# Three score banks, shared projection banks, weight splitting on GpSimd, and a new order of the work

**Profile.** The page is one execution under the profiler, slowest core; times in us unless marked ns, Lnnn a source line. Parts: engine busy times, 40 slices in busy tenths (PEclk is TensorE's granted clock), DMA queues, the critical chain, the costliest instruction groups (busy, mean ns, idle before and its releaser), DMA issues.

```text
span 172.3 us, 3591 instructions; the slowest of 8 cores (170.4 to 172.3 us)
## 1 busy us (share of the span) xinstructions
PE 163.9 (95%) x1172; PEld 128.7 (75%) x1172; DVE 138.5 (80%) x407; ACT 99.6 (58%) x210; POOL 77.2 (45%) x98
## 2 busy tenths in 40 slices
PE   7999998999999999999999988999999999999980
PEld 6865676455645556546779987998899999999960
DVE  2366879887779789877548898879997999989984
ACT  2168757875576658787797746484544334343420
POOL 8365798998959997667000342200120380000000
PEclk9999889999999999999999999999999999999998
DMA  5899995000000000000000000000000000000100
GB/s 113 227 329 306 319 326 212 0 6 0 4 0 0 0 4 0 0 4 0 2 4 0 2 0 4 0 0 0 4 2 0 0 4 0 0 8 0 34 0 30
DMA packets 4320, 8.37 MB, mean 49 GB/s; under 512 B 823, under 2 KB 3406, under 8 KB 3918
## 3 DMA queue, kind: packets, MB, share of 16 engines
q1 hardware_dynamic: 3742, 7.89, 14.8%
q10 hardware_dynamic: 560, 0.25, 0.5%
HBM read 7.88 MB, written 0.26 MB: 47 GB/s over the span
## 4 chain that ended last, share of the span: by engine, by line
PE 79%; DVE 13%; issue 3%; POOL 2%; ACT 0%; DVEq 0%; POOLq 0%
PE bank L510 10%; PE bank L522 9%; PE bank L492 9%; PE bank L734 7%; PE bank L620 4%; PE bank L453 4%; PE bank L458 4%; PE bank L719 4%; PE bank L721 4%; PE bank L720 4%; PE bank L462 3%; PE bank L469 3%; DVE acc L1172 2%; DVE acc L1318 2%; POOL rstd L1420 2%
## 5 line engine op out<-in xcount | busy, mean ns | idle before, releaser
L1053 DVE TENSOR_REDUCE nm<-bank 128x1 f32<-128x512 f32 x64 | 42.0, 686 | 8.3 <-PE bank L492 8.1
L844 ACT ACTIVATE probs<-bank 128x512 f32<-128x512 f32 x44 | 25.1, 598 | 10.4 <-PE bank L510 10.3
L939 ACT ACTIVATE gel<-bank,vec 128x256 f32<-128x256 f32 x34 | 16.2, 475 | 25.4 <-PE bank L721 24.6
L510 PE MATMUL bank<-qx,ks 128*128 128x512 f32 x64 | 29.6, 475 | 0.0
L492 PE MATMUL bank<-ks,qm 128*128 128x512 f32 x64 | 28.9, 462 | 0.5 <-DVE nm L1053 0.5
L1418 POOL TENSOR_SCALAR rstd<-mv 128x2 f32<-128x2 f32 x6 | 1.4, 232 | 40.4 <-DVE mv L1029 40.4
L734 PE MATMUL bank<-fc,a 128*128 128x128 f32 x120 | 18.6, 278 | 0.8 <-DVE acc L1318 0.5
L1318 DVE SCALAR_TENSOR_TENSOR acc<-bank,comb_all,acc 128x128 f32<-128x128 f32 x60 | 18.1, 343 | 0.3 <-PE bank L734 0.2
L620 PE MATMUL bank<-w,hz 128*128 128x128 f32 x128 | 17.2, 279 | 0.3 <-ACT hz L897 0.3
L1300 DVE SCALAR_TENSOR_TENSOR a<-bank,vec,gel 128x256 f32<-128x256 f32 x34 | 16.3, 479 | 1.4 <-issue 1.2
L492 PEld LDWEIGHTS bank<-ks,qm 128*128 128x128 f32 x64 | 12.4, 194 | 6.5 <-DVE nm L1053 1.9
(11 more groups left out here) (244 smaller groups left out, 390.9 us busy)
## 6 DMA issues: line engine op xcount, KB each, us to landing
w<-in_w SPq DMA_DIRECT2D x2, 1024.0 KB, 10.0
fc<-in_fc SPq DMA_DIRECT2D x1, 1920.0 KB, 16.4
fc<-in_fc SPq DMA_DIRECT2D x1, 960.0 KB, 18.9
rows<-in_rows SPq DMA_DIRECT2D x1, 512.0 KB
w_dt<-in_w_dt SPq DMA_DIRECT2D x1, 256.0 KB, 4.7
sfc<-in_sfc SPq DMA_DIRECT2D x1, 256.0 KB, 10.4
out<-x_all SPq DMA_DIRECT2D x2, 128.0 KB, 2.0
w_in<-in_w_in SPq DMA_DIRECT2D x1, 192.0 KB, 4.4
```

The source lines that it names most:

```text
L510: pe.matmul(ps_t[j % 2][:], ks[:, g, kt * P:(kt + 1) * P], qx[:, n % 2, 2 * rp:2 * rp + 2, :], start=True, stop=True).then_inc(t_made, 1)
L844: a.activation(prob(j), ps_t[j % 2][:], ACT.Exp, scale=SCALE).then_inc(exp_done, 1)
L939: a.activation(gel[:, k % RING, :], ps_g[k % RING][:, 0:SH], ACT.Gelu, bias=bias).then_inc(gelu_done, 1)
L1053: v.tensor_reduce(nm[:, n % 2, t, r:r + 1], ps_m[i % 2][:], AX, ALU.max, negate=True).then_inc(s_read, 1)
```

**Starting point.**

| | before |
|---|---|
| time, median of 3 (lowest to highest) | 173.97 us (173.96 to 174.62) |
| span of the profiled execution, slowest core | 172.3 us (cores 170.4 to 172.3) |
| TensorE (PE) busy | 163.9 us, 95% |
| TensorE weight loads (PEld) busy | 128.7 us, 75% |
| VectorE (DVE) busy | 138.5 us, 80% |
| ScalarE (ACT) busy | 99.6 us, 58% |
| GpSimd (POOL) busy | 77.2 us, 45% |
| chain that ended last | PE 79%, DVE 13%, issue 3%, POOL 2% |

**Reference program.**

```python
# layer 0, per sequence (512 tokens x 128)
h    = ssm(x)  +  mha_16_heads(x)                 # head size 8; softmax over all 512 keys
x1   = layernorm(x + attn_out)
gate = hierarchical softmax over 4 groups x 2 experts, the best one kept
moe  = sum_e gate[t,e] * (relu(x1 @ w1[e] + b1[e]) @ w2[e] + b2[e])      # 8 experts, 128-256-128
x    = layernorm(x1 + moe)
# layer 1
a    = linear_attention(x)                        # 4 heads of 32
gate = softmax(x @ gate_w) , the best 3 of 15
ffn  = sum_e gate[t,e] * geglu_e(x)  +  shared geglu (256 wide)          # 128-2x128-128
```

**Change tried.**

- The maxima get a third bank; the shift transposes share bank "b" and the output transposes share bank "a" with the projections. Bank "c" is now the one of the weighted sums, and layer 1's small products use it.
- Layer 0's experts alternate between two banks for the first product and two for the second, from the first expert on (before, the first four shared one bank for the first product).
- The split of layer 1's gated weights into hi and lo leaves ScalarE and VectorE and goes to GpSimd, the first four pairs once the maxima matmuls are done, the rest once the score matmuls are done. The two experts whose ReLU ran on VectorE go back to ScalarE.
- Every table of steps is new. Maxima, scores, and the parts of a layer 1 unit (up, gelu, mul, down, add) have tables of their own in place of a fixed distance. Of the `fill` matmuls one is left, at step 225.

```diff
-LAG = 16
-EARLY = 4
-RELU_ON_VECTOR = [0, 1]
-WEIGHTED = [[22, 22, 23, 25], [32, 32, 32, 32], [38, 40, 42, 42], [46, 46, 50, 50], [55, 55, 58, 58], [60, 64, 66,
-            66], [70, 71, 74, 74], [81, 88, 88, 88]]
+WEIGHTED = [[33, 39, 46, 50], [64, 69, 79, 83], [90, 91, 92, 104], [111, 112, 123, 143], [153, 154, 155, 166], [171,
+            172, 177, 178], [183, 184, 185, 186], [190, 201, 202, 205]]
-FFN1 = [184, 217]
-UNIT_DOWN = 5
-UNIT_ADD = 6
+FFN1 = {"up": [243, 245, 246, 250, 252, ...
+MAXIMA = [3, 4, 5, 7, 8, 10, 11, 12, 16, 19, 20, 21, 23, 24, 26, 28, 31, 36, 37, 41, 43, 45, 48, 49, 51, 52, 53, 56,
+SCORES = [25, 29, 30, 34, 35, 38, 40, 47, 54, 57, 60, 62, 65, 67, 70, 71, 75, 77, 81, 82, 87, 88, 95, 96, 100, 102,
-FILL = [6, 12, 8, 8, 13, 18, 11, 13, 6, 19]
+FILL = [333, 333, 333, 333, 333, 333, 333, 333, 333, 333, 333, 333, 333, 333, 333, 225, 333, 333, 333, 333, 333, 333,
+        333, 333]
...
-        ps_m, ps_t = bank[0:2], bank[2:4]
-        ps_o, ps_a, ps_b, ps_c = bank[4:8]
+        ps_m, ps_t = bank[0:3], bank[3:5]
+        ps_o, ps_a, ps_b = bank[5:8]
+        ps_c = ps_o
+        ps_up, ps_down = (ps_a, bank[1]), (ps_b, bank[0])
...
-                if i >= 2:
-                    pe.wait_ge(s_read, i - 1)
+                if i >= 3:
+                    pe.wait_ge(s_read, i - 2)
...
-                pe.matmul(ps_m[i % 2][:], q, k, start=True, stop=True).then_inc(s_made, 1)
+                pe.matmul(ps_m[i % 3][:], q, k, start=True, stop=True).then_inc(s_made, 1)
...
-                if s in PARTS_HI[1:]:                                   # ScalarE
-                    i = PARTS_HI.index(s, 1) - 1
-                    act.wait_ge(t_made, ITEMS * NI)
-                    a.copy(fc1_pair_hi(i), fc1_pair(i)).then_inc(fc1_hi, 1)
...
-                    v.tensor_tensor(lo, w, hi.bitcast(F32), ALU.subtract).then_inc(fc1_split, 1)   # VectorE
...
+            def fc1_parts(i):                                           # GpSimd
+
+                pool.wait_ge(w_ffn1, 16 * 4)
+                if i < 4:
+                    pool.wait_ge(s_made, ITEMS * NI)
+                else:
+                    pool.wait_ge(t_made, ITEMS * NI)
+                p.tensor_copy(fc1_pair_hi(i), fc1_pair(fc1, i)).then_inc(fc1_rounded, 1)
+                pool.wait_ge(fc1_rounded, i + 2)
+                p.tensor_tensor(fc1_pair(fc1_lo, i), fc1_pair(fc1, i), fc1_pair_hi(i).bitcast(F32), ALU.subtract).then_inc(fc1_split, 1)
...
+           "pieces6": 31, "scale2": 35, "w1_3": 44, "rstd1_0": 42, "residual0": 45, "pieces7": 37, "rstd1_1": 52,
+           25, "parts0": 36, "parts1": 38, "parts2": 46, "parts3": 47, "parts4": 48, "parts5": 49, "parts6": 50,
+           "parts7": 51}
```

More of the change, by code:

```diff
@@ L64 @@
[L64 to L68, removed]
@@ L80 @@
[L80 to L85, removed]
@@ L86 @@
-FFN1 = [184, 217]
+SHIFT = [18, 42, 59, 76, 99, 116, 135, 160]
+SHIFTED = [17, 44, 57, 75, 102, 116, 135, 154]
+WEIGHTED = [[33, 39, 46, 50], [64, 69, 79, 83], [90, 91, 92, 104], [111, 112, 123, 143], [153, 154, 155, 166], [171,
+            172, 177, 178], [183, 184, 185, 186], [190, 201, 202, 205]]
+OUTPUT = [49, 83, 103, 143, 168, 177, 183, 205]
+TURN = [55, 103, 120, 152, 174, 182, 192, 207]
+WRITTEN = [69, 103, 122, 152, 159, 162, 165, 169]
+AT = {"k1": 2, "k1_hi": 2, "k1_sum": 333, "q1": 6, "q1_hi": 4, "q1_sum": 333, "k2": 13, "k2_hi": 9, "k2_sum": 13,
[3 rows of a table added]
+      "z1_gate": 153, "p": 159, "p_end": 162, "scan": 155, "res": 168, "res_sum": 157, "s_turn": 219, "s_tok": 213,
+      "u0": 9, "u1": 15, "v": 1, "u0_sb": 6, "u1_sb": 11, "v_sb": 1, "k1_whole": 3, "q1_whole": 5, "q0": 0, "q0_hi":
+      0, "q0_sum": 0}
@@ new lines @@
+POST_AT = [{"onT": 156, "on_sb": 150, "proj": 164, "r1": 156, "z": 158, "turn2": 176, "x1": 176, "logits": 181,
+           "group": 161, "gexp": 181, "expert": 163, "eexp": 182, "comb": 164, "cturn": 193, "cT": 191, "bias": 200,
+           "bias_add": 166, "x1_lo": 160}, {"onT": 210, "on_sb": 207, "proj": 212, "r1": 172, "z": 174, "turn2": 217,
+           "x1": 211, "logits": 220, "group": 177, "gexp": 214, "expert": 178, "eexp": 215, "comb": 180, "cturn": 226,
+           "cT": 218, "bias": 228, "bias_add": 183, "x1_lo": 176}]
@@ new lines @@
+UP = [[189, 191, 196, 197, 211, 213, 215, 218], [222, 224, 227, 229, 232, 235, 237, 241]]
+HIDDEN = [[189, 190, 204, 206, 208, 209, 210, 212], [216, 217, 219, 221, 222, 223, 224, 226]]
+DOWN = [[204, 206, 208, 209, 214, 216, 221, 223], [230, 231, 233, 234, 236, 238, 240, 244]]
+SUM = [[167, 168, 170, 171, 173, 175, 179, 181], [186, 187, 190, 192, 193, 195, 197, 202]]
+TAIL_AT = [{"stats2": 182, "z2": 184, "gain": 185, "tanh": 220, "w": 188, "ws": 189, "stats3": 191, "xn1": 194,
[3 rows of a table added]
+GATE1_AT = [{"lsum": 199, "score": 200, "top8": 201, "rep": 203, "mask": 206, "tsum": 210, "comb": 212, "cturn1": 264,
+            "cT1": 242, "bias1": 270, "bias1_sb": 235}, {"lsum": 256, "score": 258, "top8": 260, "rep": 262, "mask":
+            264, "tsum": 266, "comb": 267, "cturn1": 298, "cT1": 289, "bias1": 300, "bias1_sb": 272}]
@@ L105, with __init__ @@
+W1_HI = [151, 159, 162, 166]
+POOL_AT = {"heads0": 1, "heads1": 4, "heads2": 6, "shifted0": 7, "heads3": 9, "shifted1": 14, "shifted2": 17,
[8 rows of a table added]
+POOL_END = 330
 class Uses:
-    def __init__(self, made, read, names):
+    def __init__(self, made, read, uses):
         self.made, self.read = made, read
-        self.at = {n: i for i, n in enumerate(names)}
+        self.at = {n: i for i, (_, n) in enumerate(uses)}
+        self.steps = [s for s, _ in uses]
     def start(self, name):
@@ L116, in full, with before @@
         return self.at[name] + 1
+    def before(self, step):
+        return sum(s < step for s in self.steps)
 class Steps:
@@ L127, in after, with in_order, ga_uses, odd_uses @@
         return self.at[name] + 1
[L130 to L134, removed]
+def in_order(at):
+    return [(s, n) for s, _, n in sorted((s, i, n) for i, (s, n) in enumerate(at))]
+def ga_uses():
+    at = [(-2, "xT_0"), (-1, "k0")] + [(AT[n], n) for n in ("k1", "k2", "k3", "z0", "z1", "p", "res", "s_turn")]
+    at += [(TURN[n], f"ot{n}") for n in range(NI)]
+    return in_order(at + [(UP[h][e], f"up{h * E0 + e}") for h in range(H) for e in range(0, E0, 2)])
+def odd_uses(steps, name):
+    return in_order([(steps[h][e], f"{name}{h * E0 + e}") for h in range(H) for e in range(1, E0, 2)])
+def gb_uses():
+    at = [(-1, "xT_1")] + [(AT[n], n) for n in ("q0", "q1", "q2", "q3")]
+    at.append((AT["bo"], "bo"))
+    at += [(SHIFT[n], f"shift{n}") for n in range(NI)]
+    for h in range(H):
+        at += [(POST_AT[h][n], f"{n}_{h}") for n in ("onT", "proj", "turn2", "logits", "cturn", "bias")]
+    at += [(DOWN[h][e], f"y{h * E0 + e}") for h in range(H) for e in range(0, E0, 2)]
+    for h in range(H):
+        at += [(LIN_AT[h]["q"], f"lq_{h}"), (LIN_AT[h]["kv"], f"lkv_{h}")]
+    at.append((LIN2_AT[0]["vk"], "vk"))
+    return in_order(at + [(LIN2_AT[h][n], f"{n}_{h}") for h in range(H) for n in ("num", "pr")])
 def gc_uses():
-    at = [(0, "bo")]
-    for n in range(NI):
-        at += [(SHIFT[n], f"shift{n}"), (TURN[n], f"ot{n}")]
+    at = []
     for h in range(H):
[L143 to L146, removed]
+        at += [(TAIL_AT[h]["turn4"], f"turn4_{h}"), (TAIL_AT[h]["logits1"], f"logits1_{h}")]
+        at += [(GATE1_AT[h]["cturn1"], f"cT1_{h}"), (GATE1_AT[h]["bias1"], f"bias1_{h}")]
+    return in_order(at + [(LIN2_AT[h]["oT"], f"loT_{h}") for h in range(H)])
 VEC = [("bq", NG), ("bk", NG), ("mbq", NG), ("mbk", NG), ("mq", 1), ("mk", 1), ("conv_w", 8), ("conv_b", 2), ("dt_b", 2),
@@ L195, in build @@
         w_gate1 = sb("w_gate1", [P, E1])
-        fc1 = sb("fc1", [P, E1, 2 * F1])
+        with nc.sbuf_tensor("fc1", [P, E1, 2 * F1], F32) as fc1:
+            pass
+        fc1_lo = sb("fc1_lo", [P, E1, 2 * F1], F32R)
         fc2 = sb("fc2", [P, E1, P])
@@ L367, in moe0_at, with place, ffn1_at, fc1_pair @@
             return None
[L369 to L377, removed]
-        def fc1_pair_hi(i):
[L381 to L388, removed]
+        def place(steps, s):
+            return steps.index(s) if s in steps else None
+        def ffn1_at(name, s):
+            k = place(FFN1[name], s)
+            return None if k is None else (k // UNITS, k % UNITS)
+        def fc1_pair(t, i):
+            return flat(t[:, 2 * i:min(2 * i + 2, E1), :])
+        def fc1_hi(e):
+            return (qm, qx)[e // 8][:].rearrange("p a r n -> p (a r) n"), e % 8
+        def fc1_pair_hi(i):
+            t, e = fc1_hi(2 * i)
+            return flat(t[:, e:e + min(2, E1 - 2 * i), :])
         def unit_weights(u, i):
@@ L394, in unit_weights, with up_use, down_use @@
                 return stack_a[:, 0, lo:lo + P], stack_a[:, 1, lo:lo + P]
-            e = u - 2
-            lo = e % 2 * 2 * F1 + i * F1
-            return fc1_pair_hi(e // 2)[:, lo:lo + F1], fc1_pair_lo(e // 2)[:, lo:lo + F1]
```

(165 more changed lines are left out.)

154 lines of the change are left out of this document (75 added, 79 removed), and 23 rows, old and new, of tables (AT, POOL_AT, TAIL_AT).

**Predicted.** The prediction took TensorE's queue to bound most of the kernel. Gains of 1.5 us each for fills, lo parts with second banks, and maxima, less 0.5 us twice, summed to 3.5 us: 170.5 us, range 166 to 175.5.

**Effect.** Run time went up by 1.9%.

| | before | changed |
|---|---|---|
| time, median | 173.97 us | 177.26 us |
| ratio, 95% interval | | 1.019 [1.016, 1.021] |
| span of the profiled execution | 172.3 us | 175.0 us |
| cores of that execution, shortest to longest | 170.4 to 172.3 us | 172.5 to 175.0 us |
| TensorE / VectorE / GpSimd busy | 163.9 / 138.5 / 77.2 us | 165.1 / 133.4 / 91.8 us |

What follows compares the result with a forecast made beforehand.

Steps and rivals of the forecast that it cites:

- Four pairs precede the second half's normalisation ... hidden.: GpSimd after the last score: four pairs, about 7.7 us, hidden while TensorE still has the first half's experts.
- The lo parts leave VectorE, 1.5 us.: VectorE sheds 5.5 us, mostly where tight (around 100 to 110 us), ScalarE its rounding; with second banks, 1.5 us gained.
- The fills, 1.5 us.: Nine of ten fills removed, 4.0 us between 16.5 and 29.4 us; TensorE partly waits there anyway, so 1.5 us gained.
- Maxima running ahead, 1.5 us.: Attention: third maxima bank and decoupled lists let maxima run ahead of VectorE's other work, gaining 1.5 us.
- More weighted blocks and the shared banks, minus 1.0 us.: Weighted blocks rise from 19 to 21, costing 0.5 us; transposes sharing the projections' banks add waits, costing 0.5 us.
- The strongest way to the other side.: Busy GpSimd (20 to 40 us) delays heads and shifts, clock falls further; attention 4 us longer: 176 us; slower: chance 0.24.

**Why the prediction was wrong.**

**The main cause.** GpSimd's in-order queue was filled up in the wrong place: long subtractions stood ahead of and among the few short instructions that the first half of the tokens waits for. Of the 15 us of splitting that moved to GpSimd, two pairs (3.8 us) went ahead of them. The four layer 0 remainders, which GpSimd had before too and finished by 68.6 us, came behind these pairs, from 68.7 to 76.7 us. This hurt in two ways. The instruction that gives the first half's `rstd` (the scale of the layer normalisation) started 1.7 us after its input was ready (73.1 against 71.4 us). And whenever a 1.28 us GpSimd subtraction ran, VectorE instructions that work in SBUF waited for its end: the two that write z (the normalised tokens) took 1.3 us each instead of 0.34 us, and in the chain of the gates behind it one took 1.04 us instead of 0.17 us. TensorE, in order too, stood 2.6 us at the transpose of z, and behind that hole the clock of most cores fell to about half, which cost another 1.4 to 1.9 us of the time: with six unused matmuls in the hole all clocks stayed whole, and the loss was 1.1% instead of 1.9 to 2.2%. The cause is shown: with the same work on GpSimd and only the critical instructions placed first, the loss was 0.6%; with GpSimd also waiting while the first half's gates are worked out (and the last two pairs later), the kernel took 172.12 us against 177.04 us for the changed one on the same chip, and 172.98 us for the kernel before. So it is the order on GpSimd; no run took the pairs off GpSimd again, and what their amount alone costs stays open.

**"Four pairs precede the second half's normalisation ... hidden."** This is the step that failed: GpSimd's added work was put at no cost, because it would be hidden behind TensorE's work on the first half's experts. The size of the pairs was right: they take 0.61 + 1.28 = 1.9 us each, and the second half's z came at 98.9 us against 97.3 us before, with TensorE already some 2 us behind. But I looked at the wrong normalisation. The diff put the first two pairs and two remainders ahead of the first half's, and there nothing hid them: TensorE stood 2.6 us. I also took an engine's work as costing only its own time; the price on VectorE was in no term of the sum.

**The lo parts leave VectorE, 1.5 us.** They did leave, VectorE is busy 133.4 us instead of 138.5, but it was not the tight engine where the time was lost: it is busy 4.00 us of the ten from 80 to 90 us. In the order that was 0.5% faster than the kernel before, part of this may be in the gain; no run separates it.

**The fills, 1.5 us.** With all ten taken out of the kernel before and nothing else changed, nothing was gained; the kernel took 173.43 us against 172.91 us. That fits fills whose 4 us TensorE otherwise spends waiting.

**Maxima running ahead, 1.5 us.** About right up to 60 us, where the lead is some 1.1 us by my estimate of the work done. On a core with a whole clock the changed kernel had done 48.6 us of matmul work at 60 us, the kernel before 47.5 us. The lead was 2.1 us at 30 us. The whole new early order made it; no run separates the third bank.

**More weighted blocks and the shared banks, minus 1.0 us.** Not to be seen apart: from 30 to 60 us the changed kernel loses 1.0 us of its lead (2.1 to 1.1 us), which would fit.

**The strongest way to the other side.** It named GpSimd and the clock, and its price was 176 us, but the mechanism was another. From 20 to 40 us GpSimd was busy 19.53 of 20 us and TensorE was still ahead of the kernel before; the clock of the slowest core there was 1.00, against 0.93 before, although the fills were gone. The delay came at 74 us, and the clock fell behind it.

**The rival that the runs put down.** Because the maxima are done by 63 us, the stretch behind could have been bound by ScalarE's exponentials. With nothing but GpSimd's order put right and its wait for the gates added, TensorE did 15.4 us of work from 70 to 85 us, as against 15.0 us before and 11.7 us in the changed kernel, with the exponentials where they were. With the order alone, without the wait, it was 12.7 us, which is why both places are named in the cause.

**What to carry to other kernels.**

Before work is moved to an engine with idle time, look at its queue, not at its busy share: which short instructions on it are waited for, and what now stands ahead of them. Count long GpSimd instructions on SBUF tensors also on VectorE's side, and keep them away from chains of small VectorE instructions, if need be by making GpSimd wait. Here a hole of 2.6 us in TensorE's stream was followed on most cores by about half a clock, and the loss was nearly double (1.9 to 2.2% against 1.1% with the hole filled); an idle stretch that cannot be removed can be filled.

**What the runs showed of the hardware that was not expected.**

- A GpSimd subtraction of 128x512 (1.28 us) stretched VectorE instructions of eight elements a partition from 0.17 us to up to 1.14 us. It did so for instructions with two inputs in SBUF and for the one-input z (0.34 to 1.30 us). Reductions of the same chain (0.15 to 0.16 us) and those that read PSUM (0.18 us) kept their time.
- In the changed kernel the same 2.6 us hole at the same place left the clock whole on three cores (1.00) and pulled it down on five (0.51 to 0.76) in one execution. Filling it left all eight whole.
